# GpSimd's indirect scatters and gathers without waits for their own landings, in a GNN and mixture-of-experts kernel

## What was changed

In the scatters, GpSimd waited ahead of the fifth transfer of a group for the landing of the first four. In the gathers of groups 0 to 23 it did the same, and ahead of a group it waited for the landing of the group before; ahead of group 24 it waited until all tiles were out and stored. All of these waits go; those for segments, for indices and for free buffers stay.

```diff
-ALONE = MIXED + 1
-BURST = 4
...
@@ -489,9 +487,6 @@
                     pool.wait_ge(tanh_done, count(i, g + 1))
                     pool.nop(nofuse=True)
                     for n in range(GB * TOPK):
-                        if n and n % BURST == 0:
-                            pool.wait_ge(scattered[k], count(i, g // RING, 16 * GB * TOPK, 1) + 16 * n)
-                            pool.nop(nofuse=True)
                         nc.gpsimd.indirect_dma_start(
                             dispatched, bass.IndirectOffsetOnAxis(slot_i[:, k, n:n + 1], 0),
                             rows[:, k, n // TOPK, n % TOPK, :], None).then_inc(scattered[k], 16)
@@ -503,18 +498,14 @@
             _, needs = nc.values_load_multi_w_load_instructions(
                 need[0:1, :], engines=[mybir.EngineType.Pool], min_val=FIRST, max_val=NT + LAG)
             for g in range(NG):
-                if g == 0 or g in SEGS or g == ALONE:
-                    pool.wait_ge(t_out, needs[len([c for c in SEGS if c <= g or g == ALONE])])
+                if g == 0 or g in SEGS:
+                    pool.wait_ge(t_out, needs[len([c for c in SEGS if c <= g])])
                 if g % PG == 0:
                     pool.wait_ge(place_done, g // PG + 1)
                 if g >= RINGM:
                     pool.wait_ge(p_n, g - RINGM + 1)
-                if 1 <= g < ALONE:
-                    pool.wait_ge(moe_in[(g - 1) % RINGM], 16 * GB * TOPK * ((g - 1) // RINGM + 1))
                 pool.nop(nofuse=True)
                 for n in range(GB * TOPK):
-                    if g < ALONE and n and n % BURST == 0:
-                        pool.wait_ge(moe_in[g % RINGM], 16 * (GB * TOPK * (g // RINGM) + n))
                     nc.gpsimd.indirect_dma_start(
                         moe_of(g)[:, n // TOPK, n % TOPK, :], None, results,
                         bass.IndirectOffsetOnAxis(place[:, g, n:n + 1], 0)).then_inc(moe_in[g % RINGM], 16)
```

## What the kernel has to compute

```python
def _L0_gnn_ref(x, adjacency, epsilon, W1, b1, rms_weight, W2, b2):
    neighbor_sum = jnp.einsum('bnm,bmd->bnd', adjacency, x)
    agg = epsilon * x + neighbor_sum
    h = jnp.einsum('bnd,dh->bnh', agg, W1) + b1
    h = jax.nn.silu(_rmsnorm(h, rms_weight))
    out = jnp.einsum('bnh,hd->bnd', h, W2) + b2
    return out
...
def _L0_ffn_ref(x, gate_w, gate_b, w1, b1, w2, b2, gamma, beta):
    gate_logits = x @ gate_w + gate_b
    topk_vals, topk_idx = jax.lax.top_k(gate_logits, K)      # K = 2 of E = 16
    topk_w = jax.nn.softmax(topk_vals, axis=-1)
    h = jax.nn.relu(jnp.einsum('bsh,ehf->bsef', x, w1) + b1)  # F = 256
    expert_out = jnp.einsum('bsef,efh->bseh', h, w2) + b2
    sel = jnp.take_along_axis(expert_out, topk_idx[:, :, :, None], axis=2)
    moe = jnp.sum(topk_w[..., None] * sel, axis=2)
    y = x + moe
    mu = jnp.mean(y, axis=-1, keepdims=True)
    var = jnp.var(y, axis=-1, keepdims=True)
    return (y - mu) / jnp.sqrt(var + EPS) * gamma + beta
x = x + _L0_gnn_ref(_layernorm(x, axis=-1), adj, ...)
x = x + _L0_ffn_ref(_layernorm(x, axis=-1), ...)
```

## Where the time went without the edit

| | before |
|---|---|
| median of 3 runs | 986.41 us (985.35 to 988.09) |
| the profiled execution: its time, its span | 995.71 us, 993.8 us |
| busy PE, DVE, ACT, POOL | 777.6, 595.6, 551.6, 510.0 us |
| granted TensorE clock, mean | 0.913 |
| 700 to 800 us: PE busy, matmul records, DMA share | 86.48 us, 496, 0.70 |
| 880 to 920 us: PE busy, matmul records, DMA share | 14.48 us, 80, 0.38 |
| 920 to 994 us: PE busy, POOL busy, DMA share | 0 us, 42.82 us, 0.27 |

### Its profile

The page is one execution under the profiler, slowest core; times in us unless marked ns, Lnnn a source line. Parts: engine busy times, 40 slices in busy tenths (PEclk is TensorE's granted clock), DMA queues, the critical chain, the costliest instruction groups (busy, mean ns, idle before and its releaser), DMA issues. The chain is left out here.

```text
span 993.8 us, 15762 instructions
## 1 busy us (share of the span) xinstructions
PE 777.6 (78%) x3649; PEld 506.5 (51%) x3650; DVE 595.6 (60%) x2164; ACT 551.6 (56%) x1123; POOL 510.0 (51%) x539
## 2 busy tenths in 40 slices
PE   5999999999989989856789888979889888980000
PEld 3455545555545545435566666657657666760000
DVE  2677787777867767753745554655755655650334
ACT  2798988999998969761223222434434344440222
POOL 2016555666566646666102555554555555557772
PEclk9999999999999989977879999999989999995555
DMA  4354443444434411132555666676776677762321
GB/s 154 129 184 148 143 142 135 138 147 148 148 123 148 133 51 45 45 109 69 158 145 158 163 159 170 169 190 179 191 189 184 186 187 208 196 187 63 98 81 67
DMA packets 136676, 140.76 MB, mean 142 GB/s; under 512 B 18323, under 2 KB 112291, under 8 KB 136358
## 3 DMA queue, kind: packets, MB, share of 16 engines
q1 hardware_dynamic: 117750, 102.67, 34.9%
q0 software_dynamic: 16384, 34.11, 12.0%
q10 hardware_dynamic: 2480, 3.34, 1.0%
HBM read 74.57 MB, written 65.49 MB: 141 GB/s over the span
## 5 line engine op out<-in xcount | busy, mean ns | idle before, releaser
L495 POOL DMA_INDIRECT dispatched<-rows,slot_i x256 | 248.0, 969 | 222.4 <-issue 156.5
L518 POOL DMA_INDIRECT work<-results,place x184 | 184.2, 1001 | 193.1 <-issue 68.4
L825 ACT ACTIVATE hid<-bank,wts 128x256 f32<-128x256 f32 x286 | 119.5, 470 | 288.0 <-PE bank L665 163.1
L1243 DVE SCALAR_TENSOR_TENSOR tout<-bank,gate,tin 128x128 f32<-128x128 f32 x274 | 83.5, 346 | 195.5 <-PE bank L680 90.0
L665 PE MATMUL bank<-tut,wts 128*128 128x256 f32 x572 | 159.6, 404 | 26.9 <-DVE tut L1221 20.1
L680 PE MATMUL bank<-w_all,hid 128*128 x1144 | 173.1, 296 | 0.0
L680 PEld LDWEIGHTS bank<-w_all,hid 128*128 128x128 f32 x1144 | 145.2, 199 | 18.1 <-issue 2.0
L544 PE MATMUL bank<-agg,w_sb 128*128 128x512 f32 x256 | 126.4, 617 | 0.0
L665 PEld LDWEIGHTS bank<-tut,wts 128*128 128x128 f32 x572 | 102.9, 200 | 42.1 <-DVE tut L1221 24.0
L559 PE MATMUL bank<-work,w_sb 128*128 128x512 f32 x256 | 118.1, 605 | 4.7 <-ACT work L810 3.6
L518 POOL DMA_INDIRECT rows<-results,place x72 | 70.9, 985 | 49.3 <-issue 26.9
(11 more groups left out here) (190 smaller groups left out, 1009.4 us busy)
## 6 DMA issues: line engine op xcount, KB each, us to landing
tin<-dispatched SPq DMA_DIRECT2D x143, 132.0 KB
wts<-in_w_exp SPq DMA_DIRECT2D x143, 129.0 KB
results<-tout SPq DMA_DIRECT2D x26, 704.0 KB
results<-tout SPq DMA_DIRECT2D x137, 128.0 KB
xs<-in_x SPq DMA_DIRECT2D x32, 256.0 KB
adj_sb<-in_adj_t SPq DMA_DIRECT2D x32, 256.0 KB
out<-agg SPq DMA_DIRECT2D x32, 256.0 KB
dispatched<-rows,slot_i POOLq DMA_INDIRECT x256
```

The lines of the kernel that those rows point to most:

```text
L495: nc.gpsimd.indirect_dma_start(dispatched, bass.IndirectOffsetOnAxis(slot_i[:, k, n:n + 1], 0), rows[:, k, n // TOPK, n % TOPK, :], None). ...
L518: nc.gpsimd.indirect_dma_start(moe_of(g)[:, n // TOPK, n % TOPK, :], None, results, bass.IndirectOffsetOnAxis(place[:, g, n:n + 1], 0)).th ...
L825: last = nc.scalar.activation(hid[:, n % 2, c, :], hid_ps[n % 2][:, c * TILE:(c + 1) * TILE], ACT.Relu, bias=wts[:, k, F + c:F + c + 1], s ...
L1243: last = nc.vector.scalar_tensor_tensor(out=into[:, k, a, :], in0=exp_ps[n % 2][:, a * D:(a + 1) * D], scalar=gate[:, n % 2, a:a + 1], in1 ...
```

## On the chip

The kernel now needs 19.3% more time.

| | before, timed beside it | after |
|---|---|---|
| median | 985.88 us | 1180.35 us (1170.86 to 1193.04, 10 runs) |
| ratio | | 1.1928, 95% interval 1.1884 to 1.1972 |
| profiled execution: span | 993.8 us | 1180.8 us |
| first gather goes out | 536.07 us | 588.58 us |
| last tile's output written | 928.90 us | 1139.07 us |

The whole difference of the two spans, 187.0 us, lies in three parts: the first gather comes 52.5 us later, the stretch from it to the last tile grows by 157.7 us (392.8 to 550.5), and the tail shrinks by 23.2 us.

What follows compares the result with a forecast made beforehand. The prediction took GpSimd's gathers to set the end. Tile stage about 100 us longer from bursts, less 50 us won at the end and some 5 us from scatters, made about +50 us: 1040 us, range 950 to 1120.

Steps and rivals of the forecast that it cites:

- That unbroken gathers stall the tiles, and that the change spreads such stretches over the tile stage: Tile stage: some 30 us lost in 40 us of unbroken gathers before; the change makes eight or nine such bursts.
- That SyncE's stores are what is held up: Last tiles, from group 24 on: four stores of SyncE took 40.15 us to go out during unbroken gathers.
- The price of a burst: Tile stage: eight or nine bursts of 20 to 40 us cost 10 to 15 us each, about 100 us in all.
- The backlog as the reason: Gather bursts: each costs less than at the old kernel's end, as the backlog is shorter and GpSimd then waits for tiles.
- The scatters: Scatter stage: without the landing waits scatters finish earlier, winning some 5 us more.
- The gain at the end: After the tiles: only groups 29 to 31 remain, 30 us plus some 20 us behind 885 us, 50 us less.
- That the wait ahead of the last eight groups costs nothing: Ahead of group 24: the wait costs nothing, as that group's first gather follows after 0.30 us.
- The rival that the prediction named: End stall belongs to the last tiles' stores alone, bursts drain as issued, about 942 us; chance of over 0.3% faster 0.28.

## Afterwards

### Why the prediction was wrong

The prediction said 1040 us (950 to 1120), slower; measured were 1180.35 us against 985.88 us. The direction was right and the size was missed.

The main cause: while GpSimd issues indirect transfers back to back, one every 1.25 us, the other engines learn late that the work they wait for is done, and SyncE's own steps slow down; the waits that the change takes away were gaps in which they kept pace. In one burst of 24 gathers (704 to 734 us) VectorE wrote an output 28.4 us after the matmuls it is made from, and ScalarE, which waits for no transfer, took a step 15.7 us after its matmuls; outside the burst this takes 0.1 us. SyncE's queue moved 1.20 MB in place of 5.57 from 705 to 740 us, with all DMA engines 30% busy, and that was all that SyncE had issued: its queue was not held up, it ran dry. The number that shows the cause: with the gather waits taken away alone the kernel took 1127.01 us, and when GpSimd then filled a scratch tile for 2.4 us ahead of every four gathers, waiting for no landing, 1005.97 us. VectorE's longest wait for these counts fell from 28.9 to 5.6 us with it. What in the chip delays them isn't shown.

Point by point:

- **That unbroken gathers stall the tiles, and that the change spreads such stretches over the tile stage: right.** It was read from the last microseconds of the kernel before, where GpSimd already ran without pause and tile outputs came 5.9, 12.7 and 21.8 us apart (888.51, then 894.41, 907.14 and 928.90 us; the prediction left out the one at 894.41 us).
- **That SyncE's stores are what is held up: wrong, a misread row.** The prediction took "four stores took 40.15 us to go out" from a row that puts four stores together. They went out at 889.89, 895.18, 907.92 and 929.67 us, in 0.3 to 0.4 us each, the last three 0.8 us after their outputs. It was the outputs that came late: the last one, at 928.90 us, is made from matmuls that were done by 900.62 us, and VectorE's last two waits for the counts of engines took 12.0 and 21.0 us, as the kernel before shows them (the second row from 896 to 930 us, in ns):

```profile
898.54 2.08 PE L680 MATMUL bank<-w_all,hid 128*128 x8
L1240 DVEq EVENT_SEMAPHORE  x2: 11974/16482/20989, 895.1 to 907.9; - x2
```

- **The price of a burst: mis-sized, the step with most of the error.** The prediction took 10 to 15 us each for eight or nine bursts, less than at the end of the kernel before, "as the backlog is shorter", about 100 us in all. Measured: ten bursts of 16 to 32 gathers ahead of the last one. From the first gather to the first of the last 24 (588.58 to 1131.84 us) it took 543 us, where the prediction counted 349 us without stalls (536 to 885 us): 194 us, 19 us a burst. (885 us seems some 12 us early: with the gaps ahead of every four gathers the last output came at 897.13 us.)
- **The backlog as the reason: wrong.** There is none. All 24 gathers of the burst were moved within a microsecond of its end; when the number under way was bounded at eight, with GpSimd free to go on, the time stayed at 1126.01 us. So a shorter burst is cheap only in so far as it is short, and even bursts of eight cost much: with a wait ahead of each group of eight put back, and none inside it, the kernel took 1074.57 us. The Trainium skill ("DMA: Bandwidth & Descriptors", section "Queues, rings and completion order") says that each DMA engine goes round robin between its queues, a packet at a time. By that rule a 128 KB store passes between the gathers' packets, and this trace agrees: the store issued at 704.15 us and the five transfers of SyncE behind it, 0.80 MB, were moved by 711 us, beside the first gathers of the burst. So the sharing of the DMA engines isn't what holds the tiles up.
- **The scatters: wrong in sign.** The prediction had them finish earlier and win some 5 us. With the scatter wait taken away alone the kernel took 1037.4 us against 987.57: 50 us lost. GpSimd's 57.1 us of landing waits went, but its waits for ScalarE rose from 7.9 to 79.7 us in the changed kernel. ScalarE ran late itself: its idle time that the trace puts down to no engine ("remote", as at the late steps above) was 35 us in the scatter stage with that wait taken away alone, and 11 us before. That the cause is the same one as with the gathers is likely, but pacing and a bound were tried on the gathers alone.
- **The gain at the end: right in size.** The last 24 gathers were expected to come after the tiles, with 55 us from there to the end (885 to 940 us). In the changed kernel they went out from 1131.84 us and the program ended 49.0 us later. Three outputs were still to come then (1132.81, 1134.98 and 1139.07 us).
- **That the wait ahead of the last eight groups costs nothing: right as to the kernel before.** GpSimd passed it 0.30 us after the gather before, at 892.27 us. Three outputs had not been written by then (894.41, 907.14 and 928.90 us), so with these inputs it did not stand for all 143 tiles, as the description of the change has it, but for a smaller number that the program worked out at runtime.

The prediction's terms make about 1035 us, 146 us less than the span of 1180.8 us. The bursts account for 94 us of that and the scatters for 58, less 6 us at the end. Against the kernel before, the first gather came 52.5 us later, the stretch from it to the last tile grew by 157.7 us, and the tail shrank by 23.2 us. The tail counts from the last tile's output; in the kernel before, that output was itself late by the stall at 889 to 929 us, which is why the tail shrinks by less than the 50 us expected.

The rival that the prediction named, that the stall at the end belongs to the last tiles' stores, that bursts of 24 drain as fast as they are issued and that the time is about 942 us, had one premise right and its conclusion wrong: the bursts do drain as they are issued, and the tiles stall all the same.

### What to carry to other kernels

A wait that an engine makes for its own transfers can be a gap that the other engines live on. Before taking such a wait away, look at a stretch where the issuing is already unbroken, and read how long after a matmul's end the step that needs it starts (here 0.1 us outside a burst and 15.7 us in one). What another queue moves, in MB, shows that something stalls, but not that the queue is the cause: compare it with what was issued. If landings need not be known, gaps do it as well (here 2.4 us ahead of every four gathers; one for every eight was too seldom). Fewer indirect transfers may help where fewer bytes do not; that was not run.

### What the runs showed that was not expected

- The bytes of an indirect transfer did not matter: with 128 rows of 128 bytes in place of 512 bytes to a gather, and no landing waits, the kernel took 1124.66 us against 1127.01 us. A gather took GpSimd about 0.95 us and 0.30 us to the next in both.
- An indirect transfer lands soon even in a burst: after the last gather of a burst, issued at 733.19 us, the queue's last packets moved at 735.1 us. The Trainium skill ("DMA: Bandwidth & Descriptors", section "Anatomy of one DMA — SWDGE (gpsimd) path") gives about 2.0 us as the fixed part of a transfer from GpSimd; the trace is near it, with 1.9 us from the issue to the last packets.
- SyncE's issuing itself slows down in a burst. The load of a tile and that of its weights have no wait between them. In the changed kernel they stand like this ahead of the stall, in it, and after it:

```profile
704.73 0.37 SPq L383 DMA_DIRECT2D tin<-dispatched  x1
705.29 0.47 SPq L385 DMA_DIRECT2D wts<-in_w_exp  x1
...
717.37 0.01 SPq L383 DMA_DIRECT2D tin<-dispatched  x1
720.20 0.70 SPq L385 DMA_DIRECT2D wts<-in_w_exp  x1
...
739.94 0.37 SPq L383 DMA_DIRECT2D tin<-dispatched  x1
740.50 0.36 SPq L385 DMA_DIRECT2D wts<-in_w_exp  x1
```

  The steps are 0.6 us outside the burst and 2.8 us in it. Even a single register step of SyncE's ahead of a load takes longer, here in the burst (one, at 715.95 us) and ahead of it (three; ns):

```profile
L383 SPq MOVE tin<-dispatched x1: 724/724/724, 715.9 to 715.9; - x1
L383 SPq MOVE tin<-dispatched x3: 29/29/29, 696.6 to 702.2; - x3
```

  So the holding up is not in the moving of the bytes. What the late counts and the slow steps share with GpSimd's issuing, these runs don't tell; that it goes with the density of indirect transfers and not with their bytes or their number under way, they do.
- TensorE's granted clock fell with its work. From 600 to 700 us it was 0.97 of full speed before and 0.70 after, with 86.82 and 65.09 us of busy time in the 100. In the burst shown above eight matmuls of line 671 took 1.16 us at 708.98 us and 2.08 us at 725.85 us, after the idle time. Over the span TensorE was busy 53.6 us longer for the same work. How much of that reached the end wasn't tried.
